# Weighted values ahead of the side products in a slot of two attention layers

**Trace summary.** The page is one execution under the profiler, slowest core; times in us unless marked ns, Lnnn a source line. Parts: engine busy times, 40 slices in busy tenths (PEclk is TensorE's granted clock), DMA queues, the critical chain, the costliest instruction groups (busy, mean ns, idle before and its releaser), DMA issues.

```text
span 635.9 us, 11794 instructions
## 1 busy us (share of the span) xinstructions
PE 545.7 (86%) x4378; PEld 318.1 (50%) x4378; DVE 452.9 (71%) x1000; ACT 313.2 (49%) x638; POOL 209.4 (33%) x232
## 2 busy tenths in 40 slices
PE   3779899999998939999697999999999999879443
PEld 1425566576657735778643435354444443325322
DVE  4877778877872684655576788888888797844465
ACT  2435666777777424541255365555546465523032
POOL 1300000000000422444103556767676747852100
PEclk9789999999999968999688999999999999979975
DMA  5431413654667233135100101010200000000000
GB/s 137 102 87 36 129 54 76 189 126 121 176 170 195 79 102 77 36 79 101 49 12 1 49 13 49 14 49 13 61 2 13 1 13 1 2 0 1 0 0 15
DMA packets 40480, 38.62 MB, mean 61 GB/s; under 512 B 16768, under 2 KB 32488, under 8 KB 40424
## 3 DMA queue, kind: packets, MB, share of 16 engines
q1 hardware_dynamic: 40424, 37.87, 22.8%
HBM read 26.42 MB, written 0.23 MB: 42 GB/s over the span
## 4 chain that ended last, share of the span: by engine, by line
PE 73%; DVE 16%; issue 5%; ACT 4%; POOL 1%; DVEq 0%; ACTq 0%; POOLq 0%
PE bank L1408 12%; PE bank L1341 10%; PE bank L1378 6%; PE bank L1330 6%; PE bank L1396 6%; DVE mxc L715 5%; PE bank L1380 5%; PE bank L1373 4%; PE bank L1545 4%; PE bank L1563 4%; PE bank L1323 3%; PE bank L1605 2%; ACT P L1163 2%; PE bank L1641 1%; PE bank L1590 1%
## 5 line engine op out<-in xcount | busy, mean ns | idle before, releaser
L715 DVE TENSOR_REDUCE mxc<-bank 128x1 f32<-128x500 f32 x336 | 214.0, 668 | 73.5 <-PE bank L1341 70.9
L1163 ACT ACTIVATE P<-bank 125x448 f32<-125x448 f32 x240 | 122.4, 546 | 59.3 <-PE bank L1380 36.5
L393 POOL TENSOR_TENSOR partial<-w,partial 125x448 f32<-125x448 f32 x72 | 84.9, 1203 | 15.0 <-ACT w L1163 12.2
L611 POOL TENSOR_TENSOR MB<-mx,mmask 128x224 bf16<-128x224 f32 x16 | 9.6, 599 | 226.8 <-DVE mx L721 193.5
L1378 PE MATMUL bank<-QS,KS 128*128 128x448 bf16 x192 | 69.0, 359 | 0.9 <-ACT QB L1144 0.9
L1373 PE MATMUL bank<-QS,KS 128*128 128x224 bf16 x384 | 65.5, 263 | 3.7 <-ACT P L1163 1.9
L1380 PE MATMUL bank<-QB,KS 128*128 128x448 bf16 x192 | 68.3, 356 | 0.0
L1341 PE MATMUL bank<-KS,QS 128*128 128x500 bf16 x168 | 62.7, 383 | 4.3 <-DVE mxc L715 4.2
L1163 ACT ACTIVATE w<-bank 125x448 f32<-125x448 f32 x96 | 49.5, 545 | 33.8 <-PE bank L1380 32.7
L393 POOL TENSOR_TENSOR partial<-P,partial 125x448 f32<-125x448 f32 x40 | 50.3, 1267 | 9.4 <-ACT P L1163 8.4
L1373 PEld LDWEIGHTS bank<-QS,KS 128*128 128x128 bf16 x384 | 32.5, 99 | 27.9 <-ACT P L1163 9.5
(11 more groups left out here) (211 smaller groups left out, 915.3 us busy)
## 6 DMA issues: line engine op xcount, KB each, us to landing
xT<-in_ctxT SPq DMA_DIRECT2D x16, 750.0 KB, 4.3
KS<-halves SPq DMA_DIRECT2D x48, 93.8 KB, 2.7
KS<-partial SPq DMA_DIRECT2D x32, 93.8 KB, 2.4
ctxN<-in_ctx SPq DMA_DIRECT2D x4, 750.0 KB
QS<-in_ctx SPq DMA_DIRECT2D x4, 750.0 KB
w<-in_L_ffn_w SPq DMA_DIRECT2D x2, 1024.0 KB
KS<-O SPq DMA_DIRECT2D x16, 93.8 KB, 2.2
KS<-KS SPq DMA_DIRECT2D x8, 187.5 KB, 2.5
```

The costliest lines, as they stand in the source:

```text
L393: unit.tensor_tensor(SP[:, half, :], a, other, ALU.add).then_inc(A[f"sum{half}"], 1)
L715: nc.vector.tensor_reduce(mxc[:, rt * NCH + j:rt * NCH + j + 1], bank[(c + par) % 2][:, 0:CH], AX.X, ALU.max)\
L1163: nc.scalar.activation(probabilities(L, k), score_bank[k % RING_S][0:KT, 0:HALF], ACT.Exp, scale=scale)\
```

**Timings so far.**

- time, median of 3 runs: 637.71 us (637.36 to 637.94)
- the profiled execution's own time: 637.63 us
- its span in the profile: 635.9 us
- TensorE (PE) busy: 545.7 us, 86%
- VectorE (DVE) busy: 452.9 us, 71%
- ScalarE (ACT) busy: 313.2 us, 49%
- GpSimd (POOL) busy: 209.4 us, 33%
- PE busy in 140 to 160 us (layer 0): 19.70 us of 20
- PE busy in 440 to 460 us (layer 1): 20.00 us of 20

**Reference program.**

```python
x = x + jnp.tanh(g_xattn[0]) * _L0_xattn_ref(_layernorm(x, axis=-1), ctx_1024, ctx_1024, ...)
x = x + jnp.tanh(g_ffn[0]) * _L0_ffn_ref(_layernorm(x, axis=-1), ...)      # top 2 of 8 experts
x = x + jnp.tanh(g_xattn[1]) * _L1_xattn_ref(_layernorm(x, axis=-1), ctx_1024, ...)
x = x + jnp.tanh(g_ffn[1]) * _L1_ffn_ref(_layernorm(x, axis=-1), ...)      # ternary weights, convolution
# in both attentions
scores = jnp.einsum('bhqd,bhkd->bhqk', q, k) / math.sqrt(D_K)
attn = jax.nn.softmax(scores, axis=-1)
ctx = jnp.einsum('bhqk,bhkd->bhqd', attn, v)
```

**Modification.** In the loop over the slots, the block that issues the weighted values stands directly behind the score product, and the slot's side products behind it. The lists of the other engines, the waits and the instructions themselves are the same.

```diff
                     elif exists(s, 1):
                         scores(A, L, s + 1, 1 - par, p + 2 - NH2)
-                    for kind, c, ahead, bk, after in L.items(s)[p]:
-                        if after is not None:
-                            after = (*after[0:2], s + after[2])
-                        item(A, L, kind, c, bk, after, s + ahead, (par + ahead) % 2)
                     if p % 4 == 1:
                         for t_ in ((p - 5) // 2, (p - 5) // 2 + 1):
                             if t_ >= 0:
                                 values(A, L, s, par, t_)
                             elif s > 0:
                                 values(A, L, s - 1, 1 - par, NT + t_)
+                    for kind, c, ahead, bk, after in L.items(s)[p]:
+                        if after is not None:
+                            after = (*after[0:2], s + after[2])
+                        item(A, L, kind, c, bk, after, s + ahead, (par + ahead) % 2)
                     if L.n == 1 and s == B - 1:
```

**Estimate beforehand.** The prediction took TensorE, busy nearly all the time in both attention loops, as the bound. It summed 637.7 + 3 - 1 to about 639.4 us, with a range of 635.8 to 642.2 us.

**Effect.** The edit cost 2.2% of the run time.

The changed kernel took 652.71 us (median of 4 runs, 651.71 to 652.89) against 637.83 us (median of 4, 637.36 to 640.13) for the kernel before beside it: a ratio of 1.0222, 95% interval 1.0199 to 1.0245. It is slower by 14.9 us, where the prediction had a loss of 1.7 us, and lies far above its range.

What follows compares the result with a forecast made beforehand.

Steps and rivals of the forecast that it cites:

- 637.7 + 3 - 1: The forecast's sum: 637.7 us, plus about 3 us lost in layer 0, minus about 1 us gained in layer 1.
- a late cast of ScalarE in layer 0: Layer 0, slot 17: cast some 0.6 us later, a score product about 0.5 us later, about 3 us in seven steps.
- elsewhere the run of max products between two values blocks is only rotated, and its waits stay: All places other than layer 0's slot 17 and layer 1's slot 5: waits stay, with no time given for them.
- The wait of 0.30 us: Layer 0, slot 17: the row maxima's product waits 0.30 us for the copied values; the change hides this wait.
- The wait of 0.95 us in layer 1: Slot 5: max product's wait for VectorE stops delaying the values; projection returns all but 0.2 us per step, about 1 us gained.

**Why the prediction was wrong.**

The direction was right, slower, and the size was not: 639.4 us was predicted, 652.7 us measured. The foreseen path, a late cast of ScalarE in layer 0, took its part in the loss; most of the loss came by a path that the prediction put at nothing. (The terms as they are written, 637.7 + 3 - 1, come to 639.7 us; that decides nothing here.)

**The step that failed: "elsewhere the run of max products between two values blocks is only rotated, and its waits stay".** This was argued from TensorE's order alone, and left out what VectorE's list has between the reductions. In layer 1, in slots 17 and 21, an add of VectorE to the softmax sums stands behind the reduction of the slot. With the max product issued behind the values, VectorE finds nothing to reduce during the values block and can't pass on to the add: at slot 21 it idled 1.73 us. The add then falls into the run of max products, and TensorE waits for VectorE there (0.63 and 0.34 us in one step). The two stretches of a step that this touches, 9.06 us before, took 10.37. With only these two adds moved ahead of the reductions in VectorE's list, TensorE's new order untouched, the kernel took 644.2 us; with only the two max products put back it took 644.2 us as well. The add of slot 17 also took 1.13 us in its late place, against 0.61 before; moved ahead it still took 0.97 us, and of the 1.31 us that the two stretches had lost 0.12 were left, so its length is the smaller part. So 8.5 of the 14.9 us come from adds held up behind a late product, and this is the main cause. The same move of the adds in the kernel before, with TensorE's old order, cost 0.2%: the adds' old place is bad only with TensorE's new order.

The Trainium skill, in "PSUM — Partial Sum Buffer", section "Engine vs sequencer instructions", calls the queues of ScalarE, VectorE and GpSimd strict FIFO. The traces agree for VectorE: with TensorE's new order the add of slot 21 ran 0.7 us after the start of the values when it stood ahead of the reduction, and was held until 2.7 us after it when it stood behind.

**ScalarE's cast in layer 0: right, and near in size.** The prediction was that the product of the row maxima, once behind the values, delays ScalarE's cast and the exponentials behind it, for about 0.5 us in a step and 3 us in all. ScalarE idled 0.61 us ahead of the cast, and the matmuls of two score products behind it waited 0.16 and 0.47 us for exponentials. With that product alone put back ahead of the values a steady step of layer 0 went from 22.69 to 22.20 us and the kernel from 652.7 to 649.0 us (by 2.3 us between the profiled executions). The same edit puts that product next to the values again, where the two take some 0.13 us less, so up to that much of the 0.49 us may not be ScalarE's. The wait of 0.30 us that the change hides there was one of the weight load; the matmuls had no wait listed. A further 0.28 us in each step of layer 0 was not foreseen, and its source is open.

**The wait of 0.95 us in layer 1: traded as foreseen, at another price, and with a loss.** The prediction let the values of slot 5 go without waiting and returned nearly all of that at the projection of slot 8, which waits for the reciprocals, for a gain of 0.2 us in a step. The 0.95 us were idle time of the weight load; the matmul of that max product had stood still for 0.51 us. The projection's matmuls, for which the kernel before has no wait listed, now wait 0.53 us, so nothing was gained. From the values of slot 1 to those of slot 13 a step takes 16.24 us in place of 15.89, a loss of 0.35 us. The step overlooked that the max product of slot 1 now stands between the values and the product of the softmax sums that starts the reciprocals: the projection of slot 8 starts 9.05 us after the values of slot 1, and 8.58 before the change. In a kernel that also had the two adds and the row maxima's product put right, the old order in slot 1 brought this back to 8.57 us, and a step fell by 0.26 us, from 30.06 to 29.80. A further 0.29 us in each step of layer 1 stays open.

**What to carry to other kernels.**

Where one engine's order is changed, read the lists of the engines that it feeds: an instruction that waits for a moved product holds up everything behind it, ready or not. Work that used to fill the gap (here an add in the shadow of the values) has to move with the product, in the consumer's list. To price it, count what each engine has between the two products in question, not only how many products lie between two long blocks. And price a wait of TensorE on the matmul's row: the weight load's row had 0.95 us where the matmul stood still for 0.51.

**What the runs showed of the hardware.**

The records show matmuls of two groups interleaved on TensorE. The product that moves the row maxima (R) has weights of 32 columns, and so do the values of layer 0; in kernel.py R stands on the array's columns from 96 on, and the first three matmuls of the values stand on those from 0, 32 and 64. In the kernel before, where R is issued ahead of the values, its timeline has:

```profile
133.79 0.40 PE L1351 MATMUL bank<-identb,MB 128*32 128x128 bf16 x4
...
133.98 0.34 PE L1396 MATMUL bank<-P,values 125*32 125x168 f32 x3
...
134.03 0.33 PE L1351 MATMUL bank<-identb,MB 128*32 128x128 bf16 x3
```

The last three matmuls of R start behind the first of the values. From R to the next score product (135.06) it is 1.27 us; in the changed kernel the values alone take 0.90 us and R alone 0.50, 1.40 in sum. So next to each other the two cost 0.13 us less.

The Trainium skill, "TensorEngine Tiling (Array Packing)", section "Key Properties", says that different tiles of the array can load weights and multiply in parallel. The trace agrees in these starts. The Trainium skill, "PSUM — Partial Sum Buffer", section "Engine vs sequencer instructions", says that matmuls start in program order. Here the measured starts differ, and they decide for this case: 133.98 us for the first of the values and 134.03 for R's last three, which are issued ahead of them.

An add of VectorE on the same shape took 0.61 to 0.62 us in some places of layer 1's steady steps and 0.87 to 1.42 us in others, before and after the change alike. Every longer one ran while GpSimd was executing an instruction, and every one that ran with GpSimd idle took 0.61 or 0.62 us; but some beside GpSimd took 0.61 us too. Whether GpSimd sets the length was not tried.
